# Eight matmuls on constants in front of TensorE's wait for x1

### Which function is being tuned?

```python
x = _layernorm(x + _L0_attn_ref(x, qkv_w, qkv_b, gate_w, gate_b, proj_w, proj_b, norm_w))   # part A
x = _layernorm(x + _L0_xattn_ref(x, ctx_2048, Wq, Wk, Wv, Wsk, Wsv, Wo))                    # part B
x = _layernorm(x + _L0_ffn_ref(x, base_w, base_b, router_w, router_b, lora_A, lora_B))      # part C

# part A: sign weights and rounded inputs; attention over the heads of one token
attn = softmax(einsum("blhd,blgd->blhg", q, k) * scale)
local = einsum("blhg,blgd->blhd", attn, v)
out = rmsnorm(local + recurrent part, norm_w)
return bitlinear(out, proj_w, proj_b)

# part B: windowed attention, 32 query heads on 8 key heads, keys of ctx and of x
q = heads(concat(ctx, x) @ Wq, 32); k, v = heads(x @ Wk, 8), heads(x @ Wv, 8)
sk, sv = heads(ctx @ Wsk, 8), heads(ctx @ Wsv, 8)
o = softmax(q @ [sk, k]^T / 4 + alibi, masked to 64 back) @ [sv, v]; return o @ Wo

# part C: x @ base_w^T + base_b + 2 * (top-2 of 8 experts, rank 16)
```

### What does the change do?

In `b1_x1`, for every batch but the first and the last, eight matmuls of the bf16 identity (128x128) with the bf16 constant `sel` (128x512) go into PSUM bank 6, between the wait that frees the bank (`pb_here.before`) and the wait for x1. Nothing reads what they write: the transposes of x1 write bank 6 next.

```diff
                     if isinstance(b, int) and b == NB - 1:
                         qc_here(pe, b)
                         keep_on(b, NB - 1, 16)
+                    elif b:
+                        for _ in range(8):
+                            pe.matmul(bank(6), eyeb, bc("sel"), start=True, stop=True)
                 x1_here(pe, b, t + 1)
                 for k in range(KT):
                     mm = pe.transpose(bank(6 + t)[:, k * P:(k + 1) * P], x1[:, t, k * P:(k + 1) * P], eye)
```

### What does the profiler show before the change?

The page is one execution under the profiler, slowest core; times in us unless marked ns, Lnnn a source line. Parts: engine busy times, 40 slices in busy tenths (PEclk is TensorE's granted clock), DMA queues, the critical chain, the costliest instruction groups (busy, mean ns, idle before and its releaser), DMA issues.

```text
span 938.3 us, 22588 instructions
## 1 busy us (share of the span) xinstructions
PE 807.2 (86%) x10182; PEld 523.8 (56%) x10227; DVE 517.6 (55%) x1061; ACT 323.9 (35%) x422; POOL 86.0 (9%) x103
## 2 busy tenths in 40 slices
PE   3787787889899889989899889989898988998996
PEld 3453664358645775458645774457634864474443
DVE  4636467445955578446945477437846374425233
ACT  5352122533243332442244323452244324330322
POOL 1102002000120002000210012000110001010001
PEclk9998999999999899999999899999999899999999
DMA  9552000000001000010001000010001000000000
GB/s 347 189 86 51 1 2 24 2 24 2 1 24 45 2 2 24 1 46 2 2 24 46 2 2 24 1 47 2 1 1 46 2 2 1 23 2 1 1 23 22
DMA packets 18878, 27.06 MB, mean 29 GB/s; under 512 B 5464, under 2 KB 7640, under 8 KB 18784
## 3 DMA queue, kind: packets, MB, share of 16 engines
q1 hardware_dynamic: 18640, 25.61, 9.0%
q10 hardware_dynamic: 144, 0.03, 0.0%
HBM read 21.44 MB, written 4.19 MB: 27 GB/s over the span
## 4 chain that ended last, share of the span: by engine, by line
PE 61%; DVE 19%; ACT 14%; issue 4%; POOL 1%; DMA 1%; ACTq 0%; POOLq 0%; SPq 0%; DVEq 0%
ACT p_b L740 8%; DVE max_b L1446 7%; PE ps L1107 7%; PE ps L1143 6%; PE ps L1028 5%; PE ps L1184 5%; PE ps L1011 4%; PE ps L1072 3%; PE ps L1048 3%; PE ps L935 3%; PE ps L862 2%; PE ps L1116 2%; PE ps L945 2%; PE ps L1036 2%; PE ps L948 2%
## 5 line engine op out<-in xcount | busy, mean ns | idle before, releaser
L740 ACT ACTIVATE p_b<-ps 128x2048 f32<-128x2048 f32 x64 | 106.5, 1664 | 116.9 <-PE ps L1116 116.9
L1446 DVE TENSOR_REDUCE max_b<-ps 128x4 f32<-128x768 f32 (+2 forms) x160 | 106.5, 710 | 43.4 <-PE ps L1084 23.7
L1107 PE MATMUL ps<-q_b,k_b 32*128 32x512 f32 (+1 forms) x512 | 66.2, 586 | 14.1 <-ACT p_b L740 8.0
L1072 PE MATMUL ps<-k_b,q_b 32*128 32x192 f32 (+2 forms) x1024 | 55.7, 332 | 24.3 <-DVE max_b L1446 22.1
L1472 DVE STREAM_TRANSPOSE o_nat<-ps 128x512 f32<-128x512 f32 x32 | 21.0, 695 | 84.9 <-PE ps L1132 84.9
L1011 PE MATMUL ps<-c_t,wq 128*128 128x256 f32 x256 | 60.7, 385 | 3.6 <-DVE out_a L1369 2.7
L1132 PE MATMUL ps<-p_b,v_b 128*32 128x256 f32 (+1 forms) x1024 | 61.7, 358 | 2.1 <-ACT p_b L740 2.0
L1326 DVE SCALAR_TENSOR_TENSOR nat<-ps,st_a,qkv_bias 128x512 f32<-128x512 f32 x48 | 35.3, 739 | 50.7 <-PE ps L862 50.5
L1072 PEld LDWEIGHTS ps<-k_b,q_b 32*128 32x128 f32 x1024 | 39.2, 184 | 41.8 <-DVE max_b L1446 35.5
L1184 PE MATMUL ps<-base_t,x_t 128*128 128x512 f32 x128 | 61.7, 608 | 0.1
L1028 PE MATMUL ps<-x_t,wq 128*128 128x256 f32 x256 | 59.9, 384 | 0.0
(11 more groups left out here) (191 smaller groups left out, 1430.1 us busy)
## 6 DMA issues: line engine op xcount, KB each, us to landing
x_in<-x SPq DMA_DIRECT2D x8, 512.0 KB, 3.6
p_b<-ctx SPq DMA_DIRECT2D x8, 512.0 KB, 4.3
y<-x SPq DMA_DIRECT2D x7, 512.0 KB, 3.0
p_b<-L_attn_qkv_w SPq DMA_DIRECT2D x2, 1024.0 KB, 6.5
p_b<-L_xattn_Wq SPq DMA_DIRECT2D x1, 2048.0 KB, 14.7
x<-L_attn_qkv_w SPq DMA_DIRECT2D x2, 512.0 KB, 9.5
x<-L_ffn_base_w SPq DMA_DIRECT2D x2, 512.0 KB, 7.2
wo<-L_xattn_Wo SPq DMA_DIRECT2D x8, 128.0 KB, 7.0
```

What stands on the lines that cost most here:

```text
L740: act.activation(p_b[:, j % 2, :, 0:cols], ps[:, 4:8, 0:cols], ACT.Exp, scale=DB ** -0.5).then_inc(pb_here.sem, 1)
L1072: pe.matmul(bank(4 + r)[:, (i % 2) * N:(i % 2) * N + 2 * n * S], q_b[strip[r], i, :, :].rearrange("p h q -> p (h q)"), k_b[strip[r], half, ...
L1107: pe.matmul(bank(4 + r)[:, 0:nb * P], k_b[strip[r], half, 2 * j:2 * j + 2, :, :].rearrange("p c s k -> p (c s k)"), q_b[strip[r], 2 * j:2 ...
L1446: ins = dve.tensor_reduce(max_b[:, half, 0, i:i + k, 2 * n:2 * n + 2], ps[:, 4 + 2 * n:6 + 2 * n, :].rearrange("p r (i n) -> p i r n", i=2 ...
```

### How fast was the old version?

| | |
|---|---|
| time, median of 3 runs | 942.38 us (940.92 to 942.7) |
| the profiled execution: its time / its span | 940.1 us / 938.3 us |
| busy: TensorE matmuls / weight loads | 807.2 us (86%) / 523.8 us (56%) |
| busy: VectorE / ScalarE / GpSimd | 517.6 us (55%) / 323.9 us (35%) / 86.0 us (9%) |
| mean granted TensorE clock | 0.976 of full speed |
| chain that ended last | PE 61%, DVE 19%, ACT 14%, issue 4% |

### Did it help?

New time over old: 0.988, so faster.

The changed kernel takes 931.14 us (median of 4 runs, 929.65 to 931.28) against 942.06 us for the kernel before on the same chip: a ratio of 0.988, 95% interval 0.9864 to 0.9895, or 10.9 us less.

A forecast was written before the change was run, and what follows sets the result against it. The prediction took TensorE to bound the kernel (busy 86% of the span). Of 15.3 us lost clock, about 11.7 us was slowed work, three quarters of it gained: 942.4 - 8.8 = 933.6 us, range 929 to 939.5.

The forecast's parts named there:

- The wait is paid twice, once empty and once at half speed: At the x1 wait, every batch pays about 2.4 us idle, then half speed behind it: 15.3 us lost clock in all.
- Eight matmuls fit into the wait: In the x1 wait, eight added matmuls take about 2.1 us, inside 2.4 us, so nothing on the path moves back.
- About 11.7 us of work are slowed: Behind the x1 waits, 15.3 us lost clock less some 0.6 us per batch idle leaves about 11.7 us slowed work.
- Three quarters of it reach the end: Of the 11.7 us behind the x1 waits, three quarters, 8.8 us, shorten the kernel; part becomes VectorE or ScalarE waits.
- The way to the other side: At the x1 wait, clock falls, matmuls end about 1 us past it in six batches: about 948 us; slower chance 0.08.

### Why was the prediction right, and the two terms that were off?

The cause of the measured gain is the granted clock of TensorE. Before the change the clock fell from 1.00 to 0.50 (2.4 to 1.2 GHz) at TensorE's wait for x1, the output of part A, in each of batches 1 to 6. In batch 4 it fell at 518.0 us, 1.5 us into a wait of 2.68 us and after 4 us in which TensorE had been busy for only 1.29 us. The eight matmuls fill most of that wait, and the clock stays at 1.00 in all six batches. From x1 of batch 1 to x1 of batch 7 it took 620.38 us and now takes 609.03 us, 11.35 us less, and the kernel went from 942.06 to 931.14 us. That it is the clock, and not the mere presence of instructions, is shown by the kernel with eight matmuls of 16 columns at the same place: they took 0.36 us, left 2.30 us idle, the clock fell again, and the time was 941.58 us, that of before. With the eight full matmuls in batches 1, 3 and 5 alone, the clock fell in batches 2, 4 and 6, these took 1.3 to 2.5 us longer than with the matmuls, and the kernel took 935.45 us.

Point by point:

- **The wait is paid twice, once empty and once at half speed.** This was right. The wait itself hardly got shorter (2.68 us, then 2.59 us); the work behind it did, above all 512 score matmuls that went from 30.2 to 23.3 us and the transposes of x1, from 14.7 to 10.6 us. One reading was loose: the 4 us that the prediction puts ahead of the wait of batch 4 (514 to 518 us) already hold 1.4 us of it, so the clock fell in the wait and not behind it. The Trainium skill, "TensorE: Matmul & The Clock Gate", section "HAM oscillation — how this bites in real kernels", tells of a kernel that waits in every step of its loop and restarts each step at half clock. By that rule, the trace agrees in four of the six batches, where the clock was 0.50 when TensorE started again; in batches 3 and 1 it fell 0.1 and 0.9 us later.
- **Eight matmuls fit into the wait.** This was right. They were put at 2.1 us in a wait of 2.4 us. They take 1.90 us (in the kernel with the matmuls in batches 1, 3 and 5, where all eight have a record), within a wait of 2.6 us, and the first transpose of x1 starts no later behind the score matmuls than it did. The 2.4 us were a mean over seven waits, one of which, in batch 0, is only some 0.5 us; the six others are 2.68 to 2.83 us.
- **About 11.7 us of work are slowed.** This term was too small. The lost clock was 15.3 us in the prediction and is 15.4 us by the stretches at half clock. From it the prediction takes 0.6 us in each batch, 3.6 us in all, for time in which TensorE idles anyway, and names no row for that. TensorE was idle for 3.5 us of the six stretches, but at a clock of 0.50 only half of this, 1.75 us, is lost clock; that leaves some 13.6 us of slowed work. That 11.7 us lies so near to the 11.35 us that came back is luck. The Trainium skill, "TensorE: Matmul & The Clock Gate", section "HAM oscillation — how this bites in real kernels", counts the cost of half speed as half of the time spent at it, which as an estimate for the 30.7 us here would be 15.4 us. The trace gives less, the 11.35 us, in part because TensorE was idle for some of that time.
- **Three quarters of it reach the end.** This was too small as well: of the 13.6 us of slowed work 11.35 us came back, 0.83 of it. With both terms 8.8 us were forecast, and 10.9 us were measured. The quarter that was to turn into waits for VectorE and ScalarE mostly didn't. TensorE's largest waits for them hardly changed (22.1 us for VectorE's maxima of part B before and 21.8 us after; 8.0 us for ScalarE's exponentials both times); its wait for VectorE's maxima of part A grew by 0.9 us, from 2.3 to 3.2 us, and the rest of the difference stays open. VectorE's wait for the output of part A's attention fell from 78.0 to 66.7 us: it had been waiting for the slowed matmuls, so its own chain moved forward with them. By the first scores of part B the six batches had made up 10.8 of the 11.35 us: these scores started 22.26, 23.29, 22.04, 23.05, 21.98 and 22.90 us behind x1 before, and 20.7 to 20.8 us after.
- **The way to the other side, eight matmuls that don't hold the clock and run past the wait at half speed (948 us).** It didn't come about at this place. With the same matmuls moved behind the wait they did run at half speed, 3.57 us in batch 1, and the kernel took 950.54 us.

Between four and eight matmuls the size of the filling mattered little here: with four instead of eight the kernel took 932.5 us, the clock falling in one batch of six in the execution that was profiled. What decides in such a case is open, since the wait left idle was 1.62 us in the batch that fell as in those that held.

### What carries over to other kernels?

Look at the granted clock in small windows behind every wait of TensorE, not only at its mean: a mean of 0.976 hid six stretches that cost 11 us of 942. Where a short wait lowers the clock ahead of a full list of work, try matmuls on constants into a free PSUM bank, in front of the wait and shorter than it: here they gave 11.35 us back. Behind the wait they cost more than they saved (950.54 us), and matmuls of 16 columns brought nothing (941.58 us). Price it batch by batch: the windows give the lost clock, and of the idle time at half clock only half is lost clock. Here three quarters of all the lost clock (11.35 of 15.4 us) came back, where VectorE waited for TensorE behind the wait.

### What did the runs show that was not expected?

- The six falls were of two kinds in turn, 1.7 and 3.4 us of lost clock, though the wait that they came with was the same (2.68 or 2.69 us in batches 1 to 5). With the matmuls in every second batch the three falls that were left were still unequal, and cost 1.3 to 2.5 us. What decides on the kind was not tested.
- The same wait doesn't always have the same end: with four matmuls it left 1.62 us idle in batches 1 and 2 alike, and the clock fell behind the first (0.64 over 4 us) and not behind the second (1.00).
- Half speed spent on constants is half speed not spent on work: with the matmuls behind the wait the kernel lost 8.0 us against the kernel before, though 3.57 us of constants stood on the path in batch 1 and nearly as much in the other batches. By the first transposes, which came 6.04 us (once 5.26 us) behind the last score matmuls in batches 1 to 5 instead of 2.68 us, that is some 3 us in each batch, of which about half was saved again behind it.
- With matmuls in front of the wait the first transpose of x1 came 2.59 us behind the last score matmul instead of 2.68 us, in each of batches 1 to 5. The clock isn't the reason: with eight matmuls of 16 columns it was 2.6 us as well, though the clock fell as before, and the kernel was no faster for it (941.58 us).
